# Side pieces of TensorE placed one step later in the turns of layer 1

### What does this kernel compute?

```python
xn = layer_norm(x, norm_w, norm_b)
q = (xn @ q_w + q_b).reshape(Bx, Tx, H, -1)
k = (xn @ k_w + k_b).reshape(Bx, Tx, H, -1)
att = jnp.einsum('bnhl,bmhl->bnmh', q, k)
att = att + (1.0 - mask) * -1000000.0
att = jax.nn.softmax(att, axis=2)
v = ((xn @ v_w + v_b) * src_mask[:, :, None]).reshape(Bx, Tx, H, -1)
y = jnp.einsum('bnmh,bmhl->bnhl', att, v).reshape(Bx, Tx, Dx)
e = jax.nn.silu(emb) @ emb_w + emb_b
scale, shift = jnp.split(e[:, None, :], 2, axis=2)
h = layer_norm(y, sb_norm_w, sb_norm_b) * (1.0 + scale) + shift
h = jax.nn.silu(h) @ out_w + out_b
return x + h
```

### What was edited?

Every side piece of the turns is placed one step later: those of `pre` (`PRE_AT`), those of `post` (`XN_POST`, `OUT_AT`), and ScalarE's second-part copies (`SECOND_PART`). The reads by ScalarE and VectorE follow their pieces, and VectorE's silu of `post` follows `OUT_AT` and moves from step 8 to step 9. VectorE's statistics and normalisation of `pre` stay in steps 0 and 1, those of `post` in steps 3 and 4. The maxima, the scores, the order of SyncE's queue and the first, preparing turn (`FIRST_PRE_AT`) stay as they are.

```diff
-        XN_POST, OUT_AT = (5, 6), (9, 10)
-        PRE_AT = {1: ("xn", 0), 2: ("xn", 1), 3: ("qk", 0), 4: ("qk", 1), 7: ("qk", 2), 8: ("qk", 3), 11: ("v", 0), 12: ("v", 1)}
-        SECOND_PART = {6: 0, 10: 1}
+        XN_POST, OUT_AT = (6, 7), (10, 11)
+        PRE_AT = {2: ("xn", 0), 3: ("xn", 1), 4: ("qk", 0), 5: ("qk", 1), 8: ("qk", 2), 9: ("qk", 3), 12: ("v", 0), 13: ("v", 1)}
+        SECOND_PART = {7: 0, 11: 1}
```

### What does the profiler show before the change?

How to read it: one execution, slowest core, us unless ns; L and a number is a source line. 1 busy time by engine, 2 the same in 40 slices (tenths; PEclk the granted TensorE clock), 3 DMA queues, 4 the chain that set the end, 5 groups by cost and what they waited for, 6 DMA issues and landing times.

```text
span 437.1 us, 6482 instructions
## 1 busy us (share of the span) xinstructions
PE 396.9 (91%) x1937; PEld 181.7 (42%) x1937; DVE 322.1 (74%) x694; ACT 245.8 (56%) x431; POOL 89.6 (21%) x82
## 2 busy tenths in 40 slices
PE   5797989988968899999988999988999998989996
PEld 1347465754635323333423334522343542233334
DVE  4567979888376797767889877779787786898123
ACT  1143342615723046777576786666688657767742
POOL 7913113040333000143000341101115300100000
PEclk9598999999996999999999999998999999999999
DMA  8930000000346220236320137611024642000101
GB/s 221 373 108 2 24 0 11 13 1 1 119 135 182 73 75 1 71 118 206 120 74 2 47 101 218 195 34 41 1 73 147 203 134 75 1 2 1 50 0 48
DMA packets 25929, 36.08 MB, mean 83 GB/s; under 512 B 2153, under 2 KB 21033, under 8 KB 25905
## 3 DMA queue, kind: packets, MB, share of 16 engines
q1 hardware_dynamic: 24944, 34.87, 25.5%
q10 hardware_dynamic: 960, 0.92, 0.7%
HBM read 20.96 MB, written 14.69 MB: 82 GB/s over the span
## 4 chain that ended last, share of the span: by engine, by line
PE 65%; DVE 19%; ACT 6%; issue 6%; POOL 3%; DMA 1%; ACTq 0%; DVEq 0%; SPq 0%; POOLq 0%
PE ps L1341 13%; PE ps L1158 12%; PE ps L1325 10%; PE ps L1296 10%; DVE row_max L976 7%; PE ps L1144 5%; DVE xn_in L806 3%; PE ps L1129 3%; PE ps L1152 3%; DVE stats L783 2%; PE ps L1204 2%; ACT probs L662 2%; PE ps L1355 1%; DVE xn_mid L806 1%; POOL rstd L470 1%
## 5 line engine op out<-in xcount | busy, mean ns | idle before, releaser
L976 DVE TENSOR_REDUCE row_max<-ps 128x1 f32<-128x512 f32 x256 | 167.4, 684 | 45.8 <-PE ps L1296 45.1
L662 ACT ACTIVATE probs<-ps 128x512 f32<-128x512 f32 x256 | 142.0, 594 | 62.8 <-PE ps L1325 62.1
L1296 PE MATMUL ps<-k_stack,q_stack 99*128 99x512 bf16 x256 | 98.9, 386 | 7.5 <-DVE row_max L976 5.6
L1325 PE MATMUL ps<-q_stack,k_stack 101*128 101x512 bf16 x256 | 96.5, 383 | 5.0 <-ACT probs L662 5.0
L1341 PE MATMUL ps<-probs,v 128*32 128x512 f32 x512 | 70.9, 612 | 0.0
L1325 PEld LDWEIGHTS ps<-q_stack,k_stack 101*128 101x128 bf16 x256 | 24.5, 97 | 66.2 <-ACT probs L662 35.3
L1296 PEld LDWEIGHTS ps<-k_stack,q_stack 99*128 99x128 bf16 x256 | 25.1, 98 | 55.8 <-DVE row_max L976 38.2
L468 POOL TENSOR_TENSOR var_eps<-mean_var,eps_col 128x4 f32<-128x4 f32 x15 | 3.0, 199 | 185.8 <-DVE mean_var L790 185.8
L1158 PE MATMUL ps<-w_out,tanh_h 128*128 128x256 f32 x128 | 30.6, 380 | 0.2
L1158 PE MATMUL ps<-w_qv,xn_t 128*128 128x512 f32 x64 | 29.0, 594 | 0.0
L482 POOL TENSOR_TENSOR qk_rest<-qk,qk_part 128x1024 f32<-128x1024 f32 x8 | 17.1, 2136 | 57.5 <-ACT qk_part L577 57.5
(11 more groups left out here) (113 smaller groups left out, 507.6 us busy)
## 6 DMA issues: line engine op xcount, KB each, us to landing
scratch<-qk_part SPq DMA_DIRECT2D x16, 384.0 KB, 2.9
q_stack<-scratch SPq DMA_DIRECT2D x16, 384.0 KB
k_stack<-scratch SPq DMA_DIRECT2D x16, 384.0 KB
scratch<-qk_part SPq DMA_DIRECT2D x16, 256.0 KB, 2.5
scratch<-qk_part SPq DMA_DIRECT2D x16, 128.0 KB, 1.8
x<-in_x SPq DMA_DIRECT2D x1, 1536.0 KB, 13.0
out<-x SPq DMA_DIRECT2D x3, 512.0 KB, 3.6
mask_wide<-in_mask_BxSx_fk SPq DMA_DIRECT2D x4, 256.0 KB, 3.1
```

The lines of the kernel that those rows point to most:

```text
L662: nc.scalar.activation(probs[:, s % PROBS, hh, :], ps[:, SCORES + u % 3, :], ACT.Exp).then_inc(probs_ready.sem, 1)
L976: nc.vector.tensor_reduce(row_max[:, g, n, m:m + 1], ps[:, MAXIMA + i % 2, :], AX.X, ALU.max).then_inc(a_read.sem, 1)
L1296: mm(ps[:, MAXIMA + i % 2, :], q_stack[0:K_MAX, h, n * P:(n + 1) * P], k_stack[0:K_MAX, h, :], start=True, stop=True).then_inc(a_ps.sem, 1)
L1325: mm(ps[:, SCORES + u % 3, :], k_stack[0:K_EXP, g * HG + hh, m * P:(m + 1) * P], q_stack[0:K_EXP, g * HG + hh, :], start=True, stop=True). ...
```

### How fast was the old version?

| | before |
|---|---|
| median of 3 runs | 437.83 us (436.17 to 438.0) |
| profiled execution, its own time | 438.88 us |
| span of the profile | 437.1 us |
| mean granted TensorE clock | 0.972 of full speed |
| TensorE matmuls busy | 396.9 us (91%) |
| VectorE busy | 322.1 us (74%) |
| ScalarE busy | 245.8 us (56%) |
| GpSimd busy | 89.6 us (21%) |
| DMA over the span | 83 GB/s mean |

### What was expected?

TensorE was taken to set the pace in the three turns that attend and prepare. The sum was 437.8 + 9 (waits for the stack) - 2 (step 1) = 444.8 us, taken as 444.5, range 438.5 to 448.5.

### Faster or slower?

The edit cost 4.8% of the run time.

The changed kernel takes 456.86 us (median of 4 runs, 456.4 to 461.18), the kernel before beside it 437.0 us (4 runs). The ratio is 1.0479, 95% interval 1.0435 to 1.0523: slower by 4.8%, where 1.7% was forecast. The profiled execution took 457.19 us, its span is 455.4 us, 18.3 us more than before.

The account below looks back on a forecast made before the run.

Parts of the forecast that it names:

- TensorE sets the pace of these turns, and a wait in its queue is lost time.: Three turns attending to one batch and preparing another: TensorE is busy for 65.68 of the 69.30 us of sixteen stretches.
- The stack comes a step later, step 10 begins earlier, and TensorE waits about 3 us in each of three turns, 9 us.: Step 10's first maximum: stack lands near 269.7, step begins near 266.4; about 3 us wait a turn, plus 9 us.
- The slack of 2.2 us: Before the change, the stack's transfers end near 265.9 us and step 10's first maximum starts at 268.17: 2.2 us spare.
- Key copies and the next maxima row, queued behind this load, slip but stay just inside their deadlines.: Loads queued behind the next batch's first stack: they slip too but still meet their deadlines; no cost was added.
- Nothing on the clock.: TensorE's matmuls after waits: the prediction named no clock change and gave it no time in the sum.
- Step 1 wins 0.7 us a turn, 2 us in all.: Step 1, where first transposes wait 0.76 us for VectorE's normalised tiles: 0.7 us gained a turn, about 2 us in all.
- The strongest way to the other side, that the stack still arrives in time.: Copy, split and transfers move less than the step; only step 1's gain remains, 435.8 us; chance of faster 0.10.

### Why the forecast had the direction and one of the two late loads, but little over a third of the size

**The main cause.** The change costs 20 us (456.9 against 437.0) because two loads of SyncE's queue then arrive later than TensorE needs them: the stack for the first row maxima of the next batch, at step 10, and the last group's maxima row, which the scores need, at step 12. With ScalarE's second-part copies put back where they were and the maxima row sent ahead of the second half's q and k parts and the second stack, the kernel took 436.1 us against 436.8 before (ratio 0.9972, interval 0.9936 to 1.0007), with every side piece of TensorE still one step later. The moved side pieces as such cost nothing net.

**Where the 20.8 us between 436.1 and 456.9 us lie**, by medians, one thing changed at a time. With the stack late, the row sent first and the wait filled with matmuls on zeros, the kernel took 445.7 us: 9.6 us for the late stack at full clock. Without the filling it took 448.4 us: 2.7 us more, with the matmuls after two of the three waits at half speed; the intervals of these two overlap, and it is the two traces, 1.6 to 1.7 us in step 10 of two turns, that show the clock's part. With the row in its old place in the queue it took 456.9 us: 8.4 us more for the row. With the stack in time the row costs about the same: 445.0 us with the copies back alone, 436.1 with the row sent first as well, 8.9 us. In the profile of the changed kernel only 2.9 us are waits for the row; the matmuls at half speed behind it make step 13 of the first attending turn 7.17 us long instead of 5.02, and some 3.4 us of the difference to the profile with the row first are falls of the clock elsewhere, so the 8.4 us hold more than the row's own wait and its clock.

Point by point:

- *TensorE sets the pace of these turns, and a wait in its queue is lost time.* Right: waits of 2.42 to 4.0 us at step 10, and step 10 longer by 4.1 to 4.9 us.
- *The stack comes a step later, step 10 begins earlier, and TensorE waits about 3 us in each of three turns, 9 us.* Right: 10.1 us in three waits, and 9.6 us of time with the row out of the way and the waits filled. In the second turn the load was issued 3.6 us later against the turn's start (3.8 forecast) and the first maximum could have started 1.5 us earlier (1.8 forecast). The slack of 2.2 us was taken from the end of the transfers; with 5.2 us from issue to use it was 1.2 us. The two smaller shifts take back about half of that miss, so the 3 us a turn were somewhat low for this turn (3.68 us) and high for the first (2.42 us).
- *Key copies and the next maxima row, queued behind this load, slip but stay just inside their deadlines.* Wrong, and this is the step that failed. The row missed its deadline at step 12 and costs 8.4 us, where the forecast had nothing and gave no landing time. The q and k parts ahead of it wait for the fourth q and k piece, which the change moved too, and whose second half stands in TensorE's queue behind the stalled first maximum. With the copies back alone (445.0 us) there was no wait for the stack and 7.7 us of waits for the row, so the row does not even need the stack's lateness; with only the copies late, in the kernel before, there was no wait for the row (446.8 us). Much of its lateness is in the load itself: issued behind the second stack it was used 4.9 us later in the first attending turn, issued ahead of it 3.1 us later.
- *Nothing on the clock.* A second miss, of a term left out: after most of the DMA waits TensorE's matmuls ran at the lower clock, 1.2 GHz. Behind the stack's waits that cost 2.7 us by the medians (448.4 against 445.7 us with the waits filled). In the first attending turn the eight weighting matmuls took 1.93 and 1.94 us instead of 1.06, right behind the two waits, at a granted clock of 0.50. Over the span the same 1937 matmuls were busy for 402.0 us instead of 396.9. The Trainium skill, page "TensorE: Matmul & The Clock Gate", section "Loop structure matters more than you think", warns that long waits for a DMA between matmuls let TensorE go cold, and that its next matmul then runs at the lower clock. Here it did so behind ten of the eleven DMA waits of 2.4 us and more.
- *Step 1 wins 0.7 us a turn, 2 us in all.* The wait for normalised tiles did go, 3.4 us, and in step 2 the weighting matmuls came 0.7 to 1.3 us earlier against the step before. But VectorE was busy for 4.09 of 4.40 us there before and after, and TensorE's waits for row maxima rose from 4.4 to 6.8 us. With both late loads mended the kernel was 0.7 us faster than before, not clear of zero.
- *The size.* The forecast of 444.5 us is 12.4 us short. By medians these are the row's 8.4, the clock's 2.7 and 1.3 of the gain of 2 us of which 0.7 came; smaller misses cancel.
- *The strongest way to the other side, that the stack still arrives in time.* It did not in any turn; even the second-part copies alone, one step later in the kernel before, gave 9.6 us of waits and 446.8 us.

### What carries over to other kernels?

Moving a producer by one step moves everything that is issued in order behind it: list each consumer of that queue with its own deadline and work out a landing time for each, with what is being transferred ahead of it. Waits do not add up as times do. Here the two mends did add up (11.9 and 8.4 us alone, 20.8 together), yet the waits for the row grew from 2.9 to 7.7 us when the stack came in time, and filling the stack's wait showed 0.8 us with the row still late and 2.7 us without. Where two arrivals are late, test both together. Slack in front of a DMA is measured to the instruction that waited for it in some trace, not to the last busy slice of the DMA engines.

### What did the runs show of the hardware?

- From the issue of the first stack's first load to the matmul that waited for all three it was 5.4, 5.2 and 5.5 us in the three turns of the changed kernel, and 5.3 us in the second turn of the kernel before with late copies. In the second turn of the changed kernel 0.9 us of it lay behind the last busy slice of the DMA engines.
- Two small loads of a maxima row were used 4.9 and 5.2 us after the first was issued where a stack was loaded just ahead of them (the changed kernel and the one with the copies back, first attending turn), and 3.1 us after where they went ahead of the stack.
- Eleven waits for a DMA in these traces lasted 2.4 to 4.2 us, and the granted clock fell behind ten of them. It did not behind 2.93 us in the kernel before with late copies (1.00 for the next 6 us), but did behind 2.42 and 2.88 us. The fall did not come at the first matmul in every case: after 2.42 us at 199.12 in the changed kernel it still took 0.39 us, and after 3.86 us at 270.71 with the row sent first it took 0.61. In the stretch behind the wait in the second attending turn of the changed kernel:

```profile
277.00:279.00 2.00, 1.93 (x9) 0.70 (x13) 0.69 (x1) 0.65 (x1) 0.00 (x0) 0.85 0.00 0
279.00:283.00 4.00, 4.00 (x20) 1.78 (x21) 1.38 (x2) 2.64 (x5) 2.13 (x1) 0.65 0.48 160
283.00:287.00 4.00, 4.00 (x23) 2.06 (x22) 2.89 (x5) 2.25 (x4) 0.00 (x0) 1.00 0.88 239
```

The eighth column is the mean granted clock: 0.85, 0.65, then 1.00 again. Here the fall came once TensorE was busy again, and lasted into the next step. With twelve matmuls on zeros in the wait and the row sent first it stayed at 1.00 through steps 10 and 11 of all three turns; in the first of them it stayed there without them too.
